# A four-layer cross-attention kernel: GpSimd adds all four key tiles of a unit's exponentials in the first layer

## The edit

For units 0 to 6, GpSimd adds all four key tiles of two heads at a time. Steps 0 and 1 add key tiles 0 and 1 of heads 2-3 and of heads 0-1, each as soon as one exponential step is there, into one tile. Steps 2 and 3 add key tiles 2 and 3 of two heads into a second tile, and then add this to the first, in place, after a hand-off by semaphore. TensorE then sums one tile. In unit 7 GpSimd does steps 0 and 1 alone, and TensorE sums three tiles as before. The waits that name additions are renumbered.

```diff
     "pool": """
-        0.fold 0 0-1, 0.fold 1 0-1, 1.zero 0 0, 0.fold 2 0-1, 0.fold 3 0, 0.me 0 0, 0.fold 3 1, 0.fold 4 0-1,
-        0.fold 5 0-1, 0.fold 6 0, 0.me 1 0, 0.fold 6 1, 0.fold 7 0, 0.me 0 1, 0.me 1 1, 1.fold 0 0-1, 1.fold 1 0-1,
+        0.fold 0 0-3, 0.fold 1 0-3, 1.zero 0 0, 0.fold 2 0-3, 0.fold 3 0-1, 0.me 0 0, 0.fold 3 2-3, 0.fold 4 0-3,
+        0.fold 5 0-3, 0.fold 6 0-1, 0.me 1 0, 0.fold 6 2-3, 0.fold 7 0-1, 0.me 0 1, 0.me 1 1, 1.fold 0 0-1,
...
                 if y == "0":
                     bank, = COUNTS.bank["0.vals", n, 0]
-                    o, of = PS[:, bank, 256:512], [(t.S[2 * n % 4], True, False)]
-                    q.wait_ge("pool.fold", "0.fold", n, 0)
-                    if n < 7:
-                        q.wait_ge("pool.fold", "0.fold", n, 1)
-                        of += [(t.S[(2 * n + 1) % 4], False, True)]
-                    else:
+                    o, of = PS[:, bank, 256:512], [(t.S[2 * n % 4], True, n < 7)]
+                    q.wait_ge("pool.fold", "0.fold", n, 3 if n < 7 else 1)
+                    if n == 7:
                         q.wait_ge("act.exp", "0.sc", n, 3)
                         of += [(t.P[(2 * n + 1) % 4][:, kt], False, kt == 1) for kt in range(2)]
...
                 if y == "0":
-                    q.wait_ge("pool.fold", "0.fold", (i - 4) // 2, i % 2)
+                    q.wait_ge("pool.fold", "0.fold", (i - 4) // 2, 2 * (i % 2) + 1)
...
             elif kind == "0.fold":
                 q.wait_ge("dve.key", "0.ke", 3)
-                q.wait_ge("act.exp", "0.sc", n, 2 * j + 1)
+                q.wait_ge("act.exp", "0.sc", n, j)
                 q.wait_ge("pe.sums", "0.sums", n - 2)
-                x = t.P[(2 * n + j) % 4]
-                for k in (0, 2):
-                    part = e.tensor_tensor(t.S[(2 * n + j) % 4][:, k:k + 2, :], x[:, 0, k:k + 2, :], x[:, 1, k:k + 2, :], ALU.add)
+                heads = slice(2 - 2 * (j % 2), 4 - 2 * (j % 2))
+                x, all4, later = t.P[(2 * n + j // 2) % 4], t.S[2 * n % 4], t.S[(2 * n + 1) % 4]
+                part = e.tensor_tensor((later if j > 1 else all4)[:, heads, :], x[:, 0, heads, :], x[:, 1, heads, :], ALU.add)
+                if j > 1:
+                    q.next_needs(part)
+                    part = e.tensor_tensor(all4[:, heads, :], all4[:, heads, :], later[:, heads, :], ALU.add)
                 part.then_inc(q.sem("pool.fold", st), 1)
...
             elif kind == "1.w1":
-                q.wait_ge("pool.fold", "0.fold", 7, 0)
+                q.wait_ge("pool.fold", "0.fold", 7, 1)
```

More of the change, by code:

```diff
@@ L112 @@
         0.start 0 0, 0.zero 0 0, 0.rowsload 0 0, 1.load 0 0, 1.rowsload 0 0, 1.load 1 0, 1.load 2 0, 0.v 0 0-1,
-        0.fold 0 0-1, 0.fold 1 0-1, 1.zero 0 0, 0.fold 2 0-1, 0.fold 3 0, 0.me 0 0, 0.fold 3 1, 0.fold 4 0-1,
-        0.fold 5 0-1, 0.fold 6 0, 0.me 1 0, 0.fold 6 1, 0.fold 7 0, 0.me 0 1, 0.me 1 1, 1.fold 0 0-1, 1.fold 1 0-1,
-        1.lato 0 0, 1.lato 1 0, 1.fold 2 0-1, 2.start 0 0, 1.fold 3 0-1, 1.bias 0 0, 1.bias 1 0, 2.mask 0 0,
-        3.vones 0 0, 2.bias 0 0, 3.pb 0 0, 2.bias 1 0""",
+        0.fold 0 0-3, 0.fold 1 0-3, 1.zero 0 0, 0.fold 2 0-3, 0.fold 3 0-1, 0.me 0 0, 0.fold 3 2-3, 0.fold 4 0-3,
+        0.fold 5 0-3, 0.fold 6 0-1, 0.me 1 0, 0.fold 6 2-3, 0.fold 7 0-1, 0.me 0 1, 0.me 1 1, 1.fold 0 0-1,
+        1.fold 1 0-1, 1.lato 0 0, 1.lato 1 0, 1.fold 2 0-1, 2.start 0 0, 1.fold 3 0-1, 1.bias 0 0, 1.bias 1 0,
+        2.mask 0 0, 3.vones 0 0, 2.bias 0 0, 3.pb 0 0, 2.bias 1 0""",
     "sp": """
```

## The program it belongs to

```python
q = jnp.einsum('oc,bct->bot', Wq, x) + bq[None, :, None]
k = jnp.einsum('oc,bct->bot', Wk, kv) + bk[None, :, None]
v = jnp.einsum('oc,bct->bot', Wv, kv) + bv[None, :, None]
...
attn = jnp.einsum('bhqd,bhdk->bhqk', q * scale, k)
attn = jnp.where(kv_mask[:, :, None, :], attn, -jnp.inf)
attn = jax.nn.softmax(attn, axis=-1)
mean = jnp.einsum('bhqk,bhkd->bhqd', attn, v)
ex2 = jnp.einsum('bhqk,bhkd->bhqd', attn, v * v)
std = jnp.sqrt(jax.nn.relu(ex2 - mean * mean))
...
out = (xn * std + mean) * mask.astype(x.dtype)
```

## Where the time went without the edit

| what | us |
|---|---|
| median of 3 executions | 443.51 |
| lowest, highest | 442.8, 470.13 |
| the profiled execution | 440.59 |
| its span, slowest core | 438.8 |
| TensorE busy | 408.4 (93%) |
| VectorE busy | 241.2 (55%) |
| ScalarE busy | 185.4 (42%) |
| GpSimd busy | 86.0 (20%) |
| GpSimd additions of the first layer, L1427 | 37.4, 30 of 1270 ns |

### One profiled run, no edit

How to read it: one execution, slowest core, us unless ns; L and a number is a source line. 1 busy time by engine, 2 the same in 40 slices (tenths; PEclk the granted TensorE clock), 3 DMA queues, 4 the chain that set the end, 5 groups by cost and what they waited for, 6 DMA issues and landing times.

```text
span 438.8 us, 7971 instructions; the slowest of 8 cores (431.3 to 438.8 us)
## 1 busy us (share of the span) xinstructions
PE 408.4 (93%) x3322; PEld 238.8 (54%) x3322; DVE 241.2 (55%) x499; ACT 185.4 (42%) x308; POOL 86.0 (20%) x96
## 2 busy tenths in 40 slices
PE   1899999999999698899999999999889999999997
PEld 0354546455785334458856467665446544555665
DVE  1467767955546459145301045777367778776223
ACT  3113443358321334533304035997513354745534
POOL 3505356268000047920002030000000000000000
PEclk9989999999999579999999999999999999999999
DMA  5891000000295500095001110000000000000001
GB/s 153 205 310 66 4 12 16 11 16 23 80 293 216 193 1 1 1 280 201 0 0 34 39 48 1 1 11 14 14 9 2 0 1 3 13 8 7 7 13 49
DMA packets 17574, 25.85 MB, mean 59 GB/s; under 512 B 3009, under 2 KB 9730, under 8 KB 17410
## 3 DMA queue, kind: packets, MB, share of 16 engines
q1 hardware_dynamic: 15442, 18.46, 13.5%
q0 software_dynamic: 1552, 6.36, 5.0%
q10 hardware_dynamic: 544, 0.52, 0.4%
HBM read 22.97 MB, written 0.52 MB: 54 GB/s over the span
## 4 chain that ended last, share of the span: by engine, by line
PE 82%; DVE 5%; ACT 4%; SPq 3%; DMA 2%; POOL 2%; issue 1%; DVEq 0%; ACTq 0%; POOLq 0%
PE PS L462 25%; PE PS L593 10%; PE PS L635 8%; PE PS L665 7%; PE PS L774 6%; PE PS L467 6%; SPq L1504 3%; PE PS L672 3%; PE PS L693 3%; PE PS L739 2%; PE PS L599 2%; PE PS L583 2%; DMA X<-in_x 2%; DVE NEGMAX L1155 2%; PE PS L625 1%; PE PS L708 1%
## 5 line engine op out<-in xcount | busy, mean ns | idle before, releaser
L939 ACT ACTIVATE P<-PS 128x1024 f32<-128x1024 f32 x64 | 63.0, 1023 | 63.1 <-PE PS L635 63.0
L1155 DVE TENSOR_REDUCE NEGMAX<-PS 128x2 f32<-128x1024 f32 x64 | 75.4, 1217 | 19.7 <-PE PS L593 19.5
L593 PE MATMUL PS<-K,Q 32*128 32x512 f32 x256 | 53.7, 630 | 2.6 <-DVE K L1079 1.0
L635 PE MATMUL PS<-Q,K 32*128 32x256 f32 x512 | 48.9, 404 | 0.9 <-DVE NEGMAX L1155 0.6
L1427 POOL TENSOR_TENSOR S<-P 128x512 f32<-128x512 f32 x30 | 37.4, 1270 | 33.6 <-ACT P L939 31.9
L635 PEld LDWEIGHTS PS<-Q,K 32*128 32x128 f32 x512 | 30.1, 184 | 16.8 <-issue 11.6
L665 PE MATMUL PS<-P,V 128*32 128x256 f32 x512 | 33.2, 384 | 0.5 <-DVE SS L1201 0.4
L1189 DVE RECIPROCAL SS<-PS 128x256 f32<-128x256 f32 x12 | 21.0, 1753 | 19.9 <-PE PS L693 19.9
L593 PEld LDWEIGHTS PS<-K,Q 32*128 32x128 f32 x256 | 17.8, 183 | 20.3 <-issue 7.5
L462 PE MATMUL PS<-YT,w_mlp_w 128*128 128x256 f32 x128 | 28.1, 379 | 0.0
L1434 POOL TENSOR_TENSOR S<-P 128x512 f32<-128x512 f32 x16 | 19.9, 1266 | 40.9 <-ACT P L931 40.9
(11 more groups left out here) (257 smaller groups left out, 613.4 us busy)
## 6 DMA issues: line engine op xcount, KB each, us to landing
w_mlp_w<-in_mlp_w SPq DMA_DIRECT2D x4, 1024.0 KB, 11.7
w_mlp_w2a<-in_mlp_w SPq DMA_DIRECT2D x1, 2048.0 KB, 8.9
w_mlp_w2b<-in_mlp_w SPq DMA_DIRECT2D x1, 2048.0 KB, 11.6
kept_rows<-in_rows POOLq DMA_DIRECT2D x1, 1088.0 KB, 13.2
w_k_w<-in_k_w POOLq DMA_DIRECT2D x1, 1024.0 KB, 11.2
w_v_w<-in_v_w POOLq DMA_DIRECT2D x1, 1024.0 KB, 13.7
w_q_w<-in_q_w POOLq DMA_DIRECT2D x1, 1024.0 KB, 16.0
w_out_w<-in_out_w POOLq DMA_DIRECT2D x1, 1024.0 KB, 18.3
```

Source lines behind the costliest of these rows:

```text
L593: x = e.matmul(PS[:, b, :], t.Q[32 * head:32 * head + 32, n % 4, qt * 128:qt * 128 + 128], t.K[32 * head:32 * head + 32, n % 4, :], start= ...
L635: x = e.matmul(PS[:, b, 256 * (kt % 2):256 * (kt % 2) + 256], t.K[r, g, kt * 128:kt * 128 + 128], t.Q[r, g, half], start=True, stop=True, ...
L939: e.activation(t.P[i % 4][:, :, head:head + 2, :], PS[:, b0:b1 + 1, :].rearrange("p h (k q) -> p k h q", k=2), ACT.Exp, scale=t.scale).the ...
L1155: x = e.tensor_reduce(NEGMAX[n % 2][:, qt, a + 64 * h:a + 64 * h + 33:32], PS[:, b0:b1 + 1, :], AX.X, ALU.max, negate=True)
```

## On the chip

Change in run time: +0.78%.

The changed kernel takes 446.63 us (median of 4 executions, 446.07 to 447.1), 1.0078 of the kernel before (95% interval 1.0053 to 1.0103): 3.5 us slower by the ratio, 3.1 us by the two medians. A later pair on another chip gave the same ratio, 1.0078 (1.0046 to 1.0111). There the span averaged over the eight cores was 439.1 us before (23 executions) and 442.0 us after (7), 2.9 us more, give or take 0.7; the mean granted clock was 0.978 and 0.971.

A forecast was written before the change was run, and what follows sets the result against it. The prediction took TensorE to bound the first layer's attention, with GpSimd on the chain at unit 5. 2.15 us back against about 2.5 us of tail and some 0.3 us of hand-offs gave +0.6 us: 444.0 us, range 441.3 to 447.0.

The forecast's parts named there:

- The tail: Units 5 to 7: GpSimd's backlog, passed on by the reciprocal, costs about 2.5 us, plus some 0.3 us of hand-offs.
- The saving of units 0 to 4: First layer, TensorE: one tile fewer to sum saves 0.43 us a unit, 5 x 0.43 = 2.15 us back.
- early units have room for most of this: Early units: GpSimd's added work mostly fits, as sums come several microseconds behind the exponentials; nothing lost yet in unit 4.
- The sum: Whole change: 2.15 us back against a tail of about 2.5 us and some 0.3 us of hand-offs, +0.6 us.

The follow-up runs named there:

- the second trace: The full change, unchanged, profiled again beside the unchanged kernel before on another chip: ratio 1.0078 (1.0046 to 1.0111).

## Looking back

### Why the prediction was wrong

The sums of a unit are TensorE's matmuls with ones, and the stage here is the stretch from the first sum matmul of unit 0 to the first of unit 7. The main cause of the measured loss is GpSimd. With six additions of 1.27 us in a unit instead of four it becomes the engine that sets the end of the first layer's last units. It works from the third exponential of unit 5 to the sums of unit 6 without a gap (94.15 to 107.81 us on one core), TensorE waits 2.03 us and 0.84 us there, and the distance from the sums of unit 4 to those of unit 7 grows from 19.1 to 21.4 or 21.7 us although TensorE has 0.43 us less to do in each of three units. The whole stage goes from 66.6 to 68.5 us. With the new scheme in units 5 to 7 alone it took 69.5 us, and in units 0 to 4 alone 65.5 us. With the full change, but without the four joining additions of units 5 and 6, it took 64.4 us.

The prediction gave 444.0 us, called it no change that counts, and the kernel took 446.63 us: inside its range, 0.8% slower where none was forecast. Step by step:

- **The tail, right.** It saw that units 5 and 6 have no room, that the delay would carry over the mask product into unit 6, and that the reciprocal would pass it on to unit 7: "about 2.5 us" and 0.3 us of hand-offs, with unit 4's saving of 0.43 us counted elsewhere, so a net 2.4 us from the sums of unit 4 to those of unit 7. Measured 2.6 and 2.4 us in the two traces. The hand-offs are 0.07 us each.
- **The saving of units 0 to 4, the step that failed.** The prediction put it at 5 x 0.43 = 2.15 us, as if all that TensorE no longer does came off the clock. From the sums of unit 0 to those of unit 4, 47.6 us before, four units gave 0.8 us in the first trace and 0.5 us in the second, where 1.7 us were counted. In unit 3 the distance from the sums of unit 2 did not shrink at all (9.9 us both times): TensorE was 0.4 us earlier at the next score matmuls and waited for VectorE there. One core before, from the sums of unit 2 on:

```profile
69.59 2.36 DVE L1155 TENSOR_REDUCE NEGMAX<-PS 128x2 f32<-128x1024 f32 x2 [0.25 <-PE PS L593]
...
70.33 1.07 PE L693 MATMUL PS<-S,ones 128*32 128x256 f32 x16
...
71.70 1.43 PE L635 MATMUL PS<-Q,K 32*128 32x256 f32 x16
```

  and after:

```profile
68.76 2.36 DVE L1152 TENSOR_REDUCE NEGMAX<-PS 128x2 f32<-128x1024 f32 x2 [0.25 <-PE PS L593]
...
69.50 0.64 PE L690 MATMUL PS<-S,ones 128*32 128x256 f32 x8
...
70.44 1.86 PE L635 MATMUL PS<-Q,K 32*128 32x256 f32 x16
```

  The same 16 records take 0.43 us more, just what the sums had given. Half of them write a bank that the second of VectorE's two maxima reads first: this maximum ends 1.61 us after the first sum matmul, and this half starts 0.05 us later, on all cores of both kernels. In unit 1 the gain went into a wait for GpSimd, which the prediction had dismissed with "early units have room for most of this". It is 0.66 us on one of eight cores in the first trace and on five in the second, where a product of VectorE had held up the last addition, and 0.10 us on the others. With the short wait the distance from the sums of unit 0 to those of unit 1 shrinks by 0.19 us, and with the long one it grows by 0.37 us. On core 0 of the changed kernel:

```profile
54.66 1.81 POOL L1427 TENSOR_TENSOR S<-S,S 128x512 f32<-128x512 f32 x1
...
56.53 0.64 PE L690 MATMUL PS<-S,ones 128*32 128x256 f32 x8 [0.66 <-POOL S L1427]
...
54.67 0.68 DVE L1119 CUSTOM_DVE_ANT_0 X<-X,MK 128x512 f32<-128x512 f32 x1
...
55.28 1.75 DVE L1119 CUSTOM_DVE_ANT_0 X<-X,MK 128x512 f32<-128x512 f32 x1
```

- **The sum.** With 0.8 or 0.5 in place of 1.7 us the prediction's +0.6 us would have been about +1.6 or +1.8 us; the stage lost 1.9 us. That is 0.4% of the time.
- **What stays open, and was put at nothing.** The prediction has no term for what follows the stage. The ratio says 3.5 us, with an interval from about 2.0 to 4.9 us in the pair on one chip. Averaged over the cores of its executions the span grew by 2.9 us, so about 1 us more than the stage lost, and the rest of the 3.5 us lies in the slowest core alone. The kernel with the new scheme in units 5 to 7 alone shows the same, averaged over four cores of its chip (3.9 us, 2.8 of them in the stage), and so does the one with TensorE kept busy (3.0 and 2.0 us). No trace here places that 1 us: the later layers differ by 4 us between two traces of one kernel.
- **The clock, a small part at most.** All eight cores of the changed kernel show a lower granted clock at some point between 96 and 104 us, and none before. It fell from 2.4 to 1.2 GHz, so this looked like a second price of the wait. With TensorE kept busy during the wait the clock stayed at 1.00, and the stage still took 68.7 us. With the sums of unit 5 moved behind other work the clock held on seven cores, and on them the stage took 68.1 to 68.6 us. Where TensorE waits at the sums of unit 6 it has slack, and its clock does not matter. On three cores of the first trace, where the clock stayed low for 6.8 us, it did not wait there and lost about 0.7 us; in the second trace no core did. Averaged over the cores that is 0.3 us in one trace and nothing in the other. The Trainium skill, "TensorE: Matmul & The Clock Gate", section "What's actually happening", says that the array's clock follows how busy it has been recently, with a cold and a warm state. The trace agrees in part: 2.03 us of idle time stood before the drop, against 0.38 us before the change, but with the new scheme in units 5 to 7 alone six of eight cores idled 2.06 us and kept the clock.

### What to carry to other kernels

Work taken from a busy engine and given to an idle one is worth the time only where the idle one has a gap at that place: GpSimd was 20% busy over the span, and full in the last units of the stage. Count a saving unit by unit, at the wait that ends last in each, instead of multiplying it: five times 0.43 us was offered, and four of the five gave 0.8 or 0.5 us together. Where one engine's backlog set the end here, neither reordering the waiting engine nor keeping its clock up brought the time back; less work on the engine with the backlog did.

### What the hardware showed that was not expected

GpSimd and VectorE held each other up where they ran at once, and which of them started first decided who paid. In the last fence above, VectorE's first masked product over SBUF takes its usual 0.68 us. The joining addition that starts beside it takes 1.81 us where others take 1.26, and VectorE's second product, which starts while the addition runs, takes 1.75 us. On core 5 the addition started first, by 0.02 us:

```profile
55.54 1.26 POOL L1427 TENSOR_TENSOR S<-S,S 128x512 f32<-128x512 f32 x1
...
55.56 1.79 DVE L1119 CUSTOM_DVE_ANT_0 X<-X,MK 128x512 f32<-128x512 f32 x1
...
57.28 0.68 DVE L1119 CUSTOM_DVE_ANT_0 X<-X,MK 128x512 f32<-128x512 f32 x1
```

There the addition keeps its 1.26 us and the first product pays. In both orders the ends fit turns taken one after the other to within 0.15 us: 55.54 + 1.26 + 0.68 = 57.48 us, measured 57.35 us; on core 0 54.67 + 0.68 + 1.26 = 56.61 us for the addition, measured 56.47 us. The Trainium skill, "SBUF — State Buffer", section "SBUF: two separate sides", says that the two engines share a port pair, that one instruction holds it to its end and that the other is blocked meanwhile; the trace agrees. For the kernel the order matters: with VectorE first TensorE waits 0.66 us for the addition, with GpSimd first 0.10 us. Before the change the addition was over before the products began, and both took under 0.7 us.
